# GpSimd's first weight split ordered behind VectorE's second layer norm

## What was changed

GpSimd waits, ahead of its first split, until `dve_xn` has reached 8, that is until VectorE has written all four normalised tiles of the second layer norm. Nothing else differs.

```diff
                 eng.affine_select(out=before[:, :, :], in_=before[:, :, :], compare_op=ALU.is_ge, fill=1.0, base=0,
                                   pattern=[[-1, NEXP], [1, NEXP]], channel_multiplier=0).then_inc(before_set, 1)
+                eng.wait_ge(dve_xn, 2 * TT)
                 for n in range(NS + 3):
                     split_lo(eng, n, n % 2, slot(n))
```

## The program it belongs to

```python
def _layernorm(x, axis=-1, eps=1e-05):
    m = jnp.mean(x, axis=axis, keepdims=True)
    v = jnp.var(x, axis=axis, keepdims=True)
    return (x - m) / jnp.sqrt(v + eps)

# second part
norm = jnp.maximum(jnp.linalg.norm(x, axis=-1, keepdims=True), EPS)
xn = x / norm * scale * gamma
h = jnp.einsum('bnd,ed->bne', xn, W_qkva)
q, kv, a = jnp.split(h, 3, axis=-1)
a = jax.nn.sigmoid(a)
_, y = jax.lax.associative_scan(binop, (a, kv), axis=1)   # y_t = a_t * y_(t-1) + kv_t
return q * y

# the block
x = x + _L0_xattn_ref(_layernorm(x), ctx_1024, ctx_1024, ...)
x = x + _L0_attn_ref(_layernorm(x), L0_attn_W_qkva, L0_attn_gamma)
x = x + _L0_ffn_ref(_layernorm(x), L0_ffn_gate_w, ...)
```

## Where the time went without the edit

| | before |
|---|---|
| time, median of 3 runs | 1793.12 us (1790.86 to 1794.0) |
| the profiled execution | 1793.35 us |
| its span in the trace | 1791.5 us |
| TensorE busy | 1752.7 us (98%) |
| VectorE busy | 1038.2 us (58%) |
| GpSimd busy | 982.9 us (55%) |
| ScalarE busy | 776.7 us (43%) |
| mean granted TensorE clock | 0.993 |

### Its profile

One profiled execution on the slowest core, in us unless ns is written; L12 is line 12 of the kernel. 1 busy time (PEld: TensorE's weight loads), 2 busy tenths in 40 slices (PEclk: granted clock), 3 DMA queues, 4 the chain that ended last, 5 costly groups with the idle time before them and its releaser, 6 DMA issues. The chain is left out here.

```text
span 1791.5 us, 26043 instructions
## 1 busy us (share of the span) xinstructions
PE 1752.7 (98%) x8771; PEld 1147.3 (64%) x8771; DVE 1038.2 (58%) x1514; ACT 776.7 (43%) x853; POOL 982.9 (55%) x386
## 2 busy tenths in 40 slices
PE   8999999999999999999999999999879999999999
PEld 6788888875555455554555554554357888888887
DVE  5434444458777777777777777777964352222222
ACT  4222222205555655556555555556613333333331
POOL 3110000106888988889888898888935144444441
PEclk9999999999999999999999999999999999999999
DMA  8475555563333333342333423322023042222220
GB/s 271 155 255 189 191 190 189 188 204 92 92 86 88 81 91 93 83 97 70 91 96 80 103 64 94 97 72 77 24 87 107 25 133 97 94 94 94 94 70 24
DMA packets 106579, 197.89 MB, mean 110 GB/s; under 512 B 9424, under 2 KB 42192, under 8 KB 98720
## 3 DMA queue, kind: packets, MB, share of 16 engines
q1 hardware_dynamic: 55184, 143.53, 27.9%
q10 hardware_dynamic: 50976, 52.43, 8.5%
q0 software_dynamic: 368, 1.25, 0.2%
HBM read 139.76 MB, written 57.41 MB: 110 GB/s over the span
## 5 line engine op out<-in xcount | busy, mean ns | idle before, releaser
L799 POOL TENSOR_TENSOR pool_sum<-pool_sum,prob 128x1024 f32<-128x1024 f32 x304 | 729.4, 2399 | 59.3 <-ACT prob L832 32.6
L989 DVE TENSOR_REDUCE mx<-psum 128x1 f32<-128x512 f32 x968 | 606.3, 684 | 187.2 <-PE psum L888 185.4
L832 ACT ACTIVATE prob<-psum 128x1024 f32<-128x1024 f32 x512 | 505.3, 1024 | 345.1 <-PE psum L917 332.3
L888 PE MATMUL psum<-ks,qmax 96*128 96x512 f32 x968 | 372.4, 430 | 0.3
L900 PE MATMUL psum<-prob,vh 128*32 128x512 f32 x2048 | 335.7, 599 | 0.3 <-ACT prob L832 0.3
L917 PE MATMUL psum<-qexp,ks 98*128 98x512 f32 x1024 | 325.2, 400 | 8.3 <-ACT prob L832 8.3
L900 PE MATMUL psum<-prob,ones 128*32 128x512 f32 x704 | 332.9, 599 | 0.0
L1176 POOL TENSOR_TENSOR bl<-raw,bh 128x2048 fp32r<-128x2048 f32 x38 | 175.3, 4619 | 264.7 <-ACT bh L1172 264.7
L888 PEld LDWEIGHTS psum<-ks,qmax 96*128 96x128 f32 x968 | 181.4, 187 | 204.6 <-issue 120.9
L917 PEld LDWEIGHTS psum<-qexp,ks 98*128 98x128 f32 x1024 | 185.4, 189 | 52.5 <-ACT prob L832 19.0
L900 PEld LDWEIGHTS psum<-prob,vh 128*32 128x32 f32 x2048 | 75.9, 109 | 176.4 <-issue 123.3
(11 more groups left out here) (161 smaller groups left out, 2099.2 us busy)
## 6 DMA issues: line engine op xcount, KB each, us to landing
ks<-kh_scratch SPq DMA_DIRECT2D x120, 256.0 KB, 4.0
kh_scratch<-khi ACTq DMA_DIRECT2D x16, 1024.0 KB, 4.3
kl_scratch<-klo ACTq DMA_DIRECT2D x16, 1024.0 KB, 6.3
v_scratch<-vsb ACTq DMA_DIRECT2D x16, 1024.0 KB, 5.1
vh<-v_scratch SPq DMA_DIRECT2D x16, 1024.0 KB, 4.9
raw<-w1T_dram SPq DMA_DIRECT2D x16, 1024.0 KB, 5.1
raw<-w2T_dram SPq DMA_DIRECT2D x16, 1024.0 KB, 5.1
craw<-ctxT_dram SPq DMA_DIRECT2D x15, 1024.0 KB, 5.5
```

The lines of the kernel that those rows point to most:

```text
L799: eng.tensor_tensor(pool_sum[u][:, :, :], so_far, pair, ALU.add).then_inc(pool_added, 1)
L832: eng.activation(prob[:, at:at + 2, :], psum[:, 2 * b:2 * b + 2, :], ACT.Exp)\
L888: ins = eng.matmul(psum[:, bank, :], qmax[n][0:3 * E, qt * P:(qt + 1) * P], ks[n][0:3 * E, kc * CH:(kc + 1) * CH], start=True, stop=True)
L989: ins = eng.tensor_reduce(mx[:, qt, kc:kc + 1], psum[:, RING[at[2]], :], AX.X, ALU.max)
```

## Forecast, written ahead of the run

The prediction took the chain through VectorE's four normalised tiles into TensorE's first product as the bound, with GpSimd's weight split the next wait. 1793.1 - 5.7 (earlier product) - 0.6 (clock) = 1786.8 us, range 1784.3 to 1789.5.

## On the chip

New time over old: 0.9966, so close to no change.

| | before | after |
|---|---|---|
| time, median of 22 runs each | 1794.41 us | 1788.53 us (1786.33 to 1791.76) |
| ratio to before, 95% interval | | 0.9966 [0.9955, 0.9976] |
| the profiled execution | 1793.35 us | 1789.28 us |
| its span in the trace | 1791.5 us | 1787.5 us |
| VectorE busy | 1038.2 us | 1030.0 us |

The ratio is worth 0.0034 x 1794.4 = 6.1 us, between 4.3 and 8.1 us; it is taken over fast runs alone, so that one run of before, at 2148.58 us, does not count in it.

A forecast was written before the change was run, and what follows sets the result against it.

The forecast's parts named there:

- The main cause: At VectorE's four normalised tiles (10.31 us): VectorE is held out while GpSimd works, about one split for each held tile.
- The tiles' own cost: Second layer norm, VectorE: four tiles at 0.56 us each from 1330.10 end near 1332.3.
- GpSimd's split becomes the wait: First product waits for GpSimd's 4.6 us split, starting near 1336.9 instead of 1342.58: 5.7 us earlier.
- The operations with a PSUM operand were not held: Transposes and activations' split, 2.1 us, aren't held beside GpSimd and end near 1334.5, before its split.
- The gain reaches the end: Later weight splits still precede their products; TensorE works 396.77 us unbroken from 1391.57, so the gain should last.
- The clock: At the first products, clock 0.50 before: most of that loss stays, 0 to 1.5 us more gain, 0.6 taken.
- The sum: Whole kernel: 1793.1 - 5.7 - 0.6 = 1786.8 us.
- The rival named in the prediction: Tiles slow for a reason other than GpSimd: product starts 2.4 us later, 1795.5 us; chance of slower 0.04.

## Review

### Why the prediction was right

**The main cause.** The kernel takes 6.1 us less because TensorE's first product behind the second layer norm starts 5.91 us sooner, counted from the start of VectorE's first tile there (6.57 us instead of 12.48). VectorE's four tiles of normalised rows took 10.31 us because two of them were each held for a whole GpSimd weight split. After the change all four took 0.54 us each, 1.93 us together. The number of held tiles is set by when GpSimd begins: when its first split was made to wait for the first tile only, two were held (4.7 us each, 1795.36 us against 1795.38 before); for two tiles, one (4.736 us); for three or four, none. With GpSimd's first two splits cut into quarters of 1.27 us and no wait at all, the longest tile took 1.51 us and the kernel 0.9954 [0.9941, 0.9968] of its time before. Wherever a tile was held in these traces, it ended 0.28 us after the GpSimd instruction beside it. So it is the length of the other engine's instruction that is paid, not a share of its traffic. The Trainium skill says this of the shared port pair (SBUF — State Buffer, "Who interferes with whom") for a VectorE instruction in a two-port mode: whichever of VectorE and GpSimd issues first gets the pair for the whole instruction, and "the other **fully blocks** (not throttle)". The runs here agree on the blocking, with 4.74 us beside a split of 4.54 us and 1.51 us beside a quarter of 1.31 us; in which mode the tiles ran, no trace here shows.

**The tiles' own cost.** The prediction read the work of one tile from the same operation in the third layer norm, 0.56 us, and put the four at 2.2 us. They took 1.93 us, since a tile takes 0.54 us and starts 0.46 us after the one before it.

**GpSimd's split becomes the wait.** The prediction did not book as gain the 8.4 us by which the tiles became shorter. It let GpSimd begin behind them, added its split of 4.6 us, and found the first product 6.8 us after the first tile, behind the 4.4 us at which the activations would be ready. Measured: GpSimd began after 2.00 us, its split took 4.53 us, and the product came after 6.57 us (12.48 before). TensorE stood still for 3.94 us ahead of it; the first of the activations' splits was done 3.91 us after the first tile's start, so GpSimd alone held TensorE for at most the last 2.66 us of these. The forecast for this step was 5.7 us, the trace has 5.91 us.

**The operations with a PSUM operand were not held.** The activations' split, which reads one operand from PSUM, ran beside GpSimd's at 2.73 us for four, the same as before with GpSimd idle. Had it been held as the tiles were, the product would have waited for it instead. But not every instruction without an operand in PSUM is held either: the row statistics, which read X alone, from the SBUF, took 0.69 us inside the split of 4.62 us that began at 1381.34 us before the change, as they did with GpSimd idle.

```profile
1382.73 0.69 DVE stats L254
```

**The gain reaches the end.** Behind the stage, TensorE's last stretch was 396.78 us (396.77 before), and the second and third weight splits came before their products. Nothing was given back.

**The clock.** The forecast put 0 to 1.5 us on it and took 0.6. The 144 products of the stage took 35.54 us instead of 36.65, 1.11 us. The granted clock after the change, in stretches of 2 us (busy us of each engine, the clock behind GpSimd's, DMA):

```profile
1340.00:1342.00 2.00, 2.00 (x8) 1.63 (x7) 0.00 (x0) 0.00 (x0) 2.00 (x1) 0.72 0.57 125
1342.00:1344.00 2.00, 2.00 (x6) 1.52 (x6) 0.00 (x0) 0.00 (x0) 2.00 (x1) 0.50 1.00 384
1344.00:1346.00 2.00, 2.00 (x10) 1.59 (x9) 0.00 (x0) 1.28 (x1) 0.10 (x1) 0.92 0.36 58
```

0.50 is the lower level, 1.2 GHz of 2.4. Before, it had fallen ahead of the products and was at 0.50 from their start at 1342.58 us through the stretch that ends at 1348:

```profile
1334.00:1336.00 2.00, 0.19 (x1) 0.19 (x2) 2.00 (x2) 0.00 (x0) 2.00 (x2) 0.71 0.00 0
1346.00:1348.00 2.00, 2.00 (x6) 1.52 (x6) 2.00 (x1) 0.83 (x2) 2.00 (x1) 0.50 0.00 0
```

After the change it fell only once the products had begun at 1339.62 us, and was back in the stretch from 1344. The loss shrank by 0.5 us more than the 0.6 us taken, and part of it stayed, as forecast.

**The sum.** 5.9 us from the stage and 1.1 us from the clock make 7.0 us in the traces. The timed runs say 6.1 us, between 4.3 and 8.1; the forecast was 6.3 us. The whole time came out 1.7 us above the 1786.8 us forecast, and 1.3 us of this is the starting point: the forecast counted from 1793.1 us, the median of three runs, and the longer series has 1794.41 us for the kernel before. The rival named in the prediction, that the tiles are slow for a reason of their own and the kernel gets slower, fell: with GpSimd held back each tile took 0.54 us.

### What to carry to other kernels

Where a few equal VectorE instructions show a mean several times that of the same operation elsewhere, look at shortest, median and longest, and lay them beside GpSimd's instructions: if the long ones last as long as one of those, VectorE is held, and its busy time is a wait. Then either order GpSimd behind VectorE where VectorE is on the path, or cut GpSimd's instruction into pieces; here the one gave 0.9966 and the other 0.9954, with overlapping intervals, and in the traces the time from the first tile's start to the end fell by 7.0 and 6.4 us, so the runs do not say which is better. Not every VectorE instruction beside GpSimd is held (those with an operand in PSUM and the row statistics were not), so look at each one's rows. Book not what the held instructions lose but the time until the next wait, since the delayed GpSimd work may end last, as it did here.

### What the runs showed that was not expected

The first 144 products took 36.65 us before, 36.65 with a wait for one tile, and 36.46 with quarters, but 35.54, 35.52 and 35.34 us with a wait for four, three and two tiles. With quarters TensorE's longest pause ahead of the products was 1.70 us, after the change 3.94 us; yet the change with the longer pause lost less to the clock. With quarters the clock was at 0.50 in both stretches from 1336 to 1340 us, with the products running from 1335.74 us; after the change only one whole stretch was at 0.50. What decides when the clock falls was not tested here; it is only shown that the longest pause alone does not order these runs.

GpSimd's split in four instructions took 5.37 us in place of 4.53, with two tiles of VectorE let in between. The trace shows no idle time between the quarters, yet VectorE got its turn each time that a quarter ended and a tile was waiting; the two quarters that began behind a held tile took 1.45 us instead of 1.27.

One more VectorE instruction is held in every trace, and the prediction does not speak of it. The split of the router's weights (gl, an eighth of a tile's columns, both operands in the SBUF) falls on GpSimd's third weight split and lasts as long as it. Before the change:

```profile
1345.26 4.56 POOL L1176 TENSOR_TENSOR bl<-raw,bh 128x2048 fp32r<-128x2048 f32 x1 [5.15 <-ACT bh L1172]
1345.36 4.55 DVE L1397 TENSOR_TENSOR gl<-graw,gh 128x64 fp32r<-128x64 f32 x1 [0.95 <-ACT gh L1227]
```

After the change it took 4.60 us. It costs nothing there: VectorE then waits for a product of TensorE, 9.75 us before the change and 4.18 us after it.
